# Layer 0 of a two-layer attention kernel: row-tile transposes two heads at a time, full-width normalisation, and new orders of work on every engine

## The chip, the cores and the metric

One core of a Trainium2 chip runs the whole program. The metric is the device time of one execution in microseconds (us), taken as the median of several executions. The engines are named as the profile names them: PE (TensorE matmuls), PEld (its weight loads), DVE (VectorE), ACT (ScalarE), POOL (GpSimd) and SP (SyncE, which here only issues transfers).

## What is computed

The image `x` has 128 channels and 256 x 256 places. Two layers follow each other, each `x = x + attention(group_norm(x))`. Layer 0, the one that is changed, reads cut to what matters:

```python
x = (pair_rep - mu) * rsqrt(var + EPS) * ln_w + ln_b      # pair_rep is group_norm(x); one mean and variance
q, k, v, g = proj(wq), proj(wk), proj(wv), sigmoid(proj(wg_w) + wg_b)     # 4 heads of 64 channels
scores = einsum('bhcij,bhcik->bhijk', q, k) / 8 + bias[:, :, None]        # for each image row i: 256 x 256 a head
a = softmax(scores, axis=-1)
o = g * einsum('bhijk,bhcik->bhcij', a, v)
return einsum('oc,bcij->boij', wrep_w, o) + wrep_b                         # and x is added outside
```

Layer 1 is attention of the same kind over the other axis with 8 heads of 32 channels; the change does not touch it.

## The kernel before, in words

The program runs in four stages: a first pass over the image for the statistics (to about 415 us of the profile), `layer0` (to about 2765 us), the statistics of its result, and `layer1`. All operands are float32; projections are made of three matmuls each (`matmul_split`: high times high, low times high, high times low part, L124 to L126).

`layer0` works on pairs of image rows, 128 of them. A pair is `p`; its rows are `r` = 0 and 1, its heads `h` = 0 to 3, and a `chunk` is two heads. Each engine has its own list of work for one pair, written out by hand in a function `pair`; `has(1)`, `has(2)`, `has(3)` in it mean that the step is done for the pair one, two or three further on, so each list is a software pipeline. Four pairs stand unrolled in a loop. The tables `NORMALISED`, `DIVIDED` and so on say at which place of its engine's list a step stands, and give the semaphore count to wait for.

The steps of a pair:

- SP loads `l_x`, `l_ln_w` and `l_ln_b` of pair p + 4 after it has stored the result of pair p (`store_and_load`). It starts when `y_ready` says that `residual` (DVE) of pair p is done, because `residual` is the last reader of the image buffer that the load overwrites. POOL waits for all three loads at once (`loaded`).
- POOL normalises (`normalise`, parts 0 to 5: subtract mean, times rstd, times `ln_w`, plus `ln_b`, high part, low part). Before, each part is one instruction for each row of 256 elements. I call part 0 n0, and so on.
- PE makes queries, keys, values and gates; ACT and DVE take them out of two PSUM banks, `b_r`, that all of these and the outputs share. PE makes scores (`scores`, L904), DVE adds the bias and finds the maximum (`biased`, L1158), ACT takes the exponent (L1066), DVE the reciprocal of the sum (`inverse`), POOL multiplies (`divide`, L739, two instructions a head).
- PE transposes the probabilities (`transposes`, L957): before, one head at a time, four transposes of 128 x 128 into one of the two banks `b_t`; ACT takes out the even heads (L1105), DVE the odd ones (L1184).
- PE multiplies with the values (`attend`, L995), DVE gates and splits (L1192, L1198), PE makes the output projection (`project_out`, with `wrep_t`), DVE adds the image (`residual`, L1206).

Layer 1 already holds the row-tile form of transposes (L1494): the two halves of 64 queries are transposed by themselves, 64 x 128 to 128 x 64, into the two banks of `m.turned`, two heads (16 transposes) a group.

Of the kernel before, what the change touches and what calls it, by code (L numbers as in the profile page):

```python
# [20 lines left out]
P = 128  # L21
# [592 lines left out]
def layer0(nc, m, x, ln_w, ln_b, x1, stats, pair_bias):  # L614
# [11 lines left out]
    NORMALISED = Turns(PAIRS, [((1, 0), 3), ((0, 0), 3), ((0, 1), 3), ((1, 1), 3), ((0, 2), 3), ((1, 2), 3), ((1, 3), 3), ((0, 3), 3), ((0, 4), 3), ((1, 4), 3), ((1, 5), 3), ((0, 5), 3)])  # L626
    DIVIDED = Turns(PAIRS, [((0, 0), 1), ((0, 3), 1), ((1, 0), 1), ((1, 1), 1), ((0, 2), 2), ((1, 3), 1), ((1, 2), 1), ((0, 1), 2)])
    QUERIES = Turns(PAIRS, [(1, 2), (0, 3)])
    KEYS = Turns(PAIRS, [(0, 3), (1, 3)])
    GATES = Turns(PAIRS, [(1, 1), (0, 2)])  # L630
    VALUES = Turns(PAIRS, [(0, 2), (1, 2)])
    SCORES = Turns(PAIRS, [((0, 1), 2), ((0, 0), 2), ((1, 0), 2), ((1, 1), 2)])
    TURNED = Turns(PAIRS, [((1, 1), 0), ((1, 3), 0), ((1, 2), 0), ((0, 1), 1), ((0, 2), 1), ((0, 0), 1), ((0, 3), 1), ((1, 0), 1)])
    ATTENDED = Turns(PAIRS, [(0, 0), (1, 0)])
    QUERIES_HIGH = Turns(PAIRS, [(1, 2), (0, 3)])
    KEYS_HIGH = Turns(PAIRS, [(0, 3), (1, 3)])
    GATES_OUT = Turns(PAIRS, [(1, 1), (0, 2)])
    VALUES_OUT = Turns(PAIRS, [(0, 2), (1, 2)])
    OUTPUT_HIGH = Turns(PAIRS, [(0, 0), (1, 0)])
    EXPS = Turns(PAIRS, [((0, 3), 1), ((0, 0), 1), ((1, 0), 1), ((1, 3), 1), ((1, 1), 1), ((1, 2), 1), ((0, 2), 2), ((0, 1), 2)])  # L640
    TURNED_OUT_ACT = Turns(PAIRS, [((1, 0), 0), ((1, 2), 0), ((0, 2), 1), ((0, 0), 1)])
    TURNED_OUT_DVE = Turns(PAIRS, [((1, 3), 0), ((0, 1), 1), ((0, 3), 1), ((1, 1), 1)])
    QUERIES_LOW = Turns(PAIRS, [(1, 2), (0, 3)])
    KEYS_LOW = Turns(PAIRS, [(0, 3), (1, 3)])
    BIASED = Turns(PAIRS, [((1, 0), 1), ((1, 3), 1), ((1, 2), 1), ((1, 1), 1), ((0, 2), 2), ((0, 1), 2), ((0, 3), 2), ((0, 0), 2)])
    INVERSES = Turns(PAIRS, [((0, 0), 1), ((1, 1), 1), ((0, 3), 1), ((1, 0), 1), ((1, 3), 1), ((1, 2), 1), ((0, 2), 2), ((0, 1), 2)])
    GATED = Turns(PAIRS, [(0, 0), (1, 0)])
    OUTPUT_LOW = Turns(PAIRS, [(0, 0), (1, 0)])
    R_BANK = {("AV", 0): 0, ("AV", 1): 1, ("G", 0): 0, ("G", 1): 0, ("K", 0): 1, ("K", 1): 0, "OUT": 0, ("Q", 0): 1, ("Q", 1): 1, ("V", 0): 1, ("V", 1): 1}
    T_BANK = {(0, 0): 0, (0, 1): 1, (0, 2): 0, (0, 3): 1, (1, 0): 0, (1, 1): 1, (1, 2): 0, (1, 3): 1}  # L650
    with ExitStack() as ctx:
# [21 lines left out]
        b_r, b_s, b_t = m.psum[0:2], m.psum[2:6], m.psum[6:8]  # L673
# [14 lines left out]
        def turned_out(engine, p, r, *heads):  # L688

            odd = heads[0] % 2  # L690
            wait(engine, t_ready[odd], (TURNED_OUT_ACT, TURNED_OUT_DVE)[odd].count(p, *((r, h) for h in heads)))

        @block.sync
        def _(sp):
# [3 lines left out]
            def load_weights(p, i):  # L698
                at = bass.ds(ROWS * p, ROWS)
                wait(sp, xn_step, NORMALISED.count(p - 2, (0, 3), (1, 3)))  # L700
                sp.dma_start(wt[:, i % 2], ln_w[:, at, :]).then_inc(loaded[i], 16)
                sp.dma_start(bt[:, i % 2], ln_b[:, at, :]).then_inc(loaded[i], 16)
# [29 lines left out]
        def _(pool):  # L732
# [9 lines left out]
            def normalise(t, k, r, part):  # L742

                p, i, tt = UNROLL * t + k, k % BUFS, t + k // UNROLL
                whole, high, low = xf[:, r], xn[0][:, k % 2, r], xn[1][:, k % 2, r]
# [5 lines left out]
                pool.wait_ge(xn_step, NORMALISED.count(p, (r, part - 1)))  # L751
                if part == 1:
                    nc.gpsimd.tensor_tensor(whole, whole, m.rstd[:], ALU.mult).then_inc(xn_step, 1)
                elif part == 2:
                    nc.gpsimd.tensor_tensor(whole, whole, wt[:, k % 2, r], ALU.mult).then_inc(xn_step, 1)
                elif part == 3:
                    nc.gpsimd.tensor_tensor(whole, whole, bt[:, k % 2, r], ALU.add).then_inc(xn_step, 1)
                elif part == 4:
# [3 lines left out]
                    wait(pool, v_mm, VALUES.count(p - 2, r))  # L762
# [5 lines left out]
            def pair(t, k, has):  # L768
                if has(3):
                    normalise(t, k + 3, 1, 0)  # L770
                    normalise(t, k + 3, 0, 0)
                    normalise(t, k + 3, 0, 1)
                if has(1):
                    divide(t, k + 1, 0, 0)
                if has(3):
                    normalise(t, k + 3, 1, 1)
                    normalise(t, k + 3, 0, 2)
                    normalise(t, k + 3, 1, 2)
                    normalise(t, k + 3, 1, 3)
                    normalise(t, k + 3, 0, 3)  # L780
                    normalise(t, k + 3, 0, 4)
                    normalise(t, k + 3, 1, 4)
                    normalise(t, k + 3, 1, 5)
                    normalise(t, k + 3, 0, 5)
                if has(1):
                    divide(t, k + 1, 0, 3)
                    divide(t, k + 1, 1, 0)
                    divide(t, k + 1, 1, 1)
                if has(2):
                    divide(t, k + 2, 0, 2)  # L790
                if has(1):
                    divide(t, k + 1, 1, 3)
                    divide(t, k + 1, 1, 2)
                if has(2):
                    divide(t, k + 2, 0, 1)
# [3 lines left out]
        def _(pe):  # L799
# [6 lines left out]
            def queries(t, k, j):  # L806

                p = UNROLL * t + k
                pe.wait_ge(xn_step, NORMALISED.count(p, (0, 5), (1, 5)))
                if j == 0:  # L810
                    bank = 1
                    if exists(p - 1):
                        pe.wait_ge(v_ready, VALUES_OUT.count(p - 1, 1))
                    elif exists(p - 3):
                        pe.wait_ge(o_ready, GATED.count(p - 3, 1))
                else:
                    bank = 1
                    if exists(p):
                        pe.wait_ge(k_ready, KEYS_LOW.count(p, 0))
                    elif exists(p - 1):  # L820
                        pe.wait_ge(v_ready, VALUES_OUT.count(p - 1, 1))
                    elif exists(p - 3):
                        pe.wait_ge(o_ready, GATED.count(p - 3, 1))
                both_rows(b_r[bank], [w[:, 0, j] for w in m.wqk], k).then_inc(q_mm, 1)

            def keys(t, k, j):

                p = UNROLL * t + k
                pe.wait_ge(xn_step, NORMALISED.count(p, (0, 5), (1, 5)))
                if j == 0:  # L830
                    bank = 1
                    if exists(p):
# [1039 lines left out]
```

## Time and profile before

| | |
|---|---|
| median of 3 runs | 4658.87 us (4652.19 to 4661.58) |
| the profiled execution itself | 4655.87 us |
| its span, first to last instruction | 4654.1 us |
| busy share over the span | PE 95%, PEld 76%, DVE 83%, ACT 80%, POOL 78% |
| mean granted TensorE clock | 0.973 of full speed |

The share of an engine is the time in which at least one of its instructions ran. Shares are means over stages with different limits, so layer 0 is read by itself below. In the timelines each row is a run of instructions that follow each other: the start of the first, the time from there to the end of the last, engine, line, operation, and in brackets how long the engine sat idle before it and for whom. Matmuls overlap, so what a group costs PE is the distance from its start to the next group's start, and not its duration.

### The profile page before, as it was taken

What the parts mean: (1) busy time and instruction counts of PE and PEld (TensorE: products, weight loads), DVE (VectorE), ACT (ScalarE), POOL (GpSimd) and SP (SyncE); (2) the same over time, 40 slices, a digit from 0 to 9 for tenths busy, and PEclk for the clock granted to TensorE, in tenths of its full rate; (3) what the DMA queues carried; (4) which work ended last, traced back from release to release, by engine and by line L of the source; (5) the groups of instructions that cost most, each with busy time, mean ns of one, the idle gap of its engine ahead of it and who ended that gap; (6) DMA issues with size and microseconds to landing.
All of it is one profiled execution on the core that took longest, in us unless ns stands there. A gap on an engine that the chain in (4) does not pass through costs nothing. (4 is left out here: it accounts for less than half of the span.)

```text
span 4654.1 us, 156931 instructions
## 1 busy us (share of the span) xinstructions
PE 4429.2 (95%) x47159; PEld 3529.1 (76%) x47159; DVE 3867.1 (83%) x12844; ACT 3707.1 (80%) x11384; POOL 3621.2 (78%) x6054
## 2 busy tenths in 40 slices
PE   5666999999999999999999989999999999999998
PEld 1224777777777777777777768888888888888887
DVE  5443888889888998889888978888888888888887
ACT  2225888888888888888888868888888888888886
POOL 3443888898888888888888847777777777777776
PEclk7778999999999999999999989999999999999999
DMA  9996111111111111111111111111111111111111
GB/s 354 355 352 230 56 55 63 54 63 55 61 57 58 60 55 62 54 63 54 63 54 63 54 48 47 57 54 54 54 54 54 54 54 54 54 57 56 56 54 36
DMA packets 237493, 383.62 MB, mean 82 GB/s; under 512 B 18804, under 2 KB 156664, under 8 KB 225016
## 3 DMA queue, kind: packets, MB, share of 16 engines
q1 hardware_dynamic: 237304, 381.64, 24.3%
q8 instruction: 53, 0.87, 0.1%
q14 instruction: 136, 1.11, 0.1%
HBM read 309.22 MB, written 72.35 MB: 82 GB/s over the span
## 5 line engine op out<-in xcount | busy, mean ns | idle before, releaser
L1772 POOL TENSOR_SCALAR l_probs<-l_probs,l_inv 128x256 f32<-128x256 f32 x2048 | 949.3, 486 | 430.2 <-DVE l_inv L1673 429.6
L739 POOL TENSOR_SCALAR l_probs<-l_probs,l_inv 128x256 f32<-128x256 f32 x2048 | 942.6, 482 | 103.4 <-DVE l_inv L1166 103.1
L1574 ACT ACTIVATE l_probs<-bank,l_neg_max 128x256 f32<-128x256 f32 x2048 | 945.8, 488 | 91.8 <-DVE l_neg_max L1667 89.6
L1066 ACT ACTIVATE l_probs<-l_probs,l_neg_max 128x256 f32<-128x256 f32 x2048 | 1014.1, 499 | 0.4 <-DVE l_neg_max L1158 0.3
L1158 DVE CUSTOM_DVE_ANT_0 l_probs<-bank,bias 128x256 f32<-128x256 f32 x2048 | 743.1, 419 | 4.0 <-PE bank L904 2.5
L1683 DVE TENSOR_TENSOR l_probs_t<-bank,bias 128x512 f32<-128x512 f32 x1024 | 659.2, 686 | 70.5 <-PE bank L1494 65.2
L1667 DVE TENSOR_REDUCE l_neg_max<-bank 128x2 f32<-128x512 f32 x1024 | 661.1, 678 | 2.5 <-PE bank L1478 2.5
L957 PE MATMUL bank<-ident,l_probs 128*128 128x128 f32 x4096 | 614.9, 278 | 0.3 <-ACT l_probs_t L1105 0.3
L957 PEld LDWEIGHTS bank<-ident,l_probs 128*128 128x128 f32 x4096 | 467.0, 141 | 136.3 <-issue 49.8
L995 PE MATMUL bank<-l_probs_t,l_v 128*64 128x256 f32 x4096 | 498.5, 385 | 0.7 <-ACT l_probs_t L1105 0.7
L1574 ACT ACTIVATION_READ_ACCUMULATOR l_probs<-bank,l_neg_max 128x1 f32 x2048 | 449.9, 220 | 0.0
L995 PEld LDWEIGHTS bank<-l_probs_t,l_v 128*64 128x64 f32 x4096 | 271.3, 136 | 180.0 <-issue 68.2
L1066 ACT ACTIVATION_READ_ACCUMULATOR l_probs<-l_probs,l_neg_max 128x1 f32 x2048 | 390.9, 191 | 0.0
L1494 PEld LDWEIGHTS bank<-ident,l_probs 64*128 64x128 f32 x8192 | 293.4, 138 | 109.2 <-issue 58.6
L1494 PE MATMUL bank<-ident,l_probs 64*128 64x64 f32 x8192 | 363.4, 228 | 5.6 <-DVE l_probs_t L1683 2.9
L1184 DVE COPY l_probs_t<-bank 128x512 f32<-128x512 f32 x512 | 349.3, 682 | 1.4 <-PE bank L957 1.2
L1074 ACT ACTIVATE l_q_high<-bank 128x512 fp32r<-128x512 f32 x256 | 153.2, 599 | 241.5 <-PE bank L126 241.5
L904 PE MATMUL bank<-l_k_high,l_q_high 64*128 64x256 f32 x2048 | 316.5, 306 | 0.3 <-DVE l_neg_max L1158 0.3
L576 POOL TENSOR_TENSOR fp_ln_w<-fp_x,fp_ln_w 128x2048 f32<-128x2048 f32 x32 | 144.4, 4512 | 217.2 <-PE bank L465 217.2
L1105 ACT ACTIVATE l_probs_t<-bank 128x512 f32<-128x512 f32 x512 | 300.2, 586 | 6.1 <-PE bank L957 6.1
L749 POOL TENSOR_TENSOR l_xf<-l_x,mean 128x256 f32<-128x256 f32 x256 | 182.6, 735 | 146.3 <-DMA l_ln_b<-in_L_conv_ln_b_dram 146.3
L1673 DVE RECIPROCAL l_inv<-l_total 128x2 f32<-128x2 f32 x1024 | 149.2, 158 | 175.0 <-ACT l_probs L1574 155.6
(207 smaller groups left out, 13753.4 us busy)
## 6 DMA issues: line engine op xcount, KB each, us to landing
fp_x<-in_x_dram SPq DMA_DIRECT2D x32, 1024.0 KB, 5.9
fp_ln_w<-in_L_conv_ln_w_dram SPq DMA_DIRECT2D x32, 1024.0 KB, 8.3
fp_ln_b<-in_L_conv_ln_b_dram SPq DMA_DIRECT2D x32, 1024.0 KB, 10.6
l_x<-in_x_dram SPq DMA_DIRECT2D x128, 256.0 KB, 3.0
l_ln_w<-in_L_conv_ln_w_dram SPq DMA_DIRECT2D x128, 256.0 KB, 3.3
l_ln_b<-in_L_conv_ln_b_dram SPq DMA_DIRECT2D x128, 256.0 KB, 3.5
x<-l_y SPq DMA_DIRECT2D x128, 256.0 KB, 2.0
l_x<-x SPq DMA_DIRECT2D x128, 256.0 KB, 2.9
```

The source lines that it names most:

```text
L739: last = nc.gpsimd.tensor_scalar(probs[:, r, h, c], probs[:, r, h, c], inv[:, r, h, c:c + 1], 1.0, ALU.mult, ALU.mult)
L904: last = nc.tensor.matmul(b_s[2 * chunk + j][:, c * W:(c + 1) * W], q[a][channels, k % 2, chunk, r, c * P:(c + 1) * P], kk_[b][channels, k ...
L957: last = nc.tensor.transpose(b_t[bank][:, kc * W + qc * P:kc * W + (qc + 1) * P], probs[:, r, h, qc, kc * P:(kc + 1) * P], m.ident[:])
L995: last = nc.tensor.matmul(b_r[bank][D0 * j:D0 * (j + 1), chunk * W:(chunk + 1) * W], v[:, k % 2, r, kc, h * D0:(h + 1) * D0], probs_t[:, r ...
L1066: last = nc.scalar.activation(probs[:, r, h, c], probs[:, r, h, c], ACT.Exp, bias=neg_max[:, r, h, c:c + 1], scale=-1.0, accum_out=total[: ...
L1158: last = nc.vector.tensor_tensor_reduce(out=probs[:, r, h, c], in0=b_s[h][:, c * W:(c + 1) * W], in1=m.bias0[:, c, h], scale=-1.0, scalar= ...
L1184: nc.vector.tensor_copy(probs_t[:, r, h], b_t[T_BANK[r, h]][:].rearrange("p (a c) -> p a c", a=KC)).then_inc(t_ready[1], 1)
L1494: last = nc.tensor.transpose(m.turned[:, half, at:at + HALF], probs[rows_of, h, qc, kc * P:(kc + 1) * P], m.ident[rows_of, rows_of])
L1574: last = nc.scalar.activation(probs[:, h, c], b_s[h % 4][:, c * W:(c + 1) * W], ACT.Exp, bias=neg_max[:, h, c:c + 1], accum_out=total[:, h ...
L1667: nc.vector.tensor_reduce(neg_max[:, h], b_s[h % 4][:].rearrange("p (a c) -> p a c", a=KC), AX.X, ALU.max, negate=True).then_inc(max_ready, 1)
L1683: nc.vector.tensor_tensor(of_half(probs_t[:, k % 2, heads]), m.turned[:, half].rearrange("p (x j) -> p x j", j=HALF), of_half(m.bias1[:, h ...
L1772: last = nc.gpsimd.tensor_scalar(probs[:, h, c], probs[:, h, c], inv[:, h, c:c + 1], 1.0, ALU.mult, ALU.mult)
```

## The change

Four things are done in `layer0`:

1. `transposes` works on a chunk (two heads) by row tiles of 64 queries, 16 transposes of 64 x 128, half of them into each bank of `m.turned`. After each group ACT takes out the bank of the first halves and DVE that of the second halves, each 512 elements written with a stride. The next group waits for both (`turned_out`).
2. `normalise` takes both rows in one instruction of 512 elements, six instructions a pair for twelve.
3. The orders of work of PE, ACT, DVE and POOL are new, with the tables and the banks (`R_BANK`) that go with them.
4. The loops of `layer0` (of all engines but DVE, whose list is fully unrolled) are built by `placed.Fori(..., head_slot=...)`, as layer 1's are, which adds a jump ahead of the loop.

The core of the diff:

```diff
-    NORMALISED = Turns(PAIRS, [((1, 0), 3), ((0, 0), 3), ((0, 1), 3), ((1, 1), 3), ((0, 2), 3), ((1, 2), 3), ((1, 3), 3), ((0, 3), 3), ((0, 4), 3), ((1, 4), 3), ((1, 5), 3), ((0, 5), 3)])
+    NORMALISED = Turns(PAIRS, [(0, 2), (1, 2), (2, 2), (3, 2), (4, 2), (5, 2)])
...
-            over_rows(engine, PAIRS, UNROLL, pair, ahead=AHEAD, behind=1, hinted=hinted, stops=stops)
+            over_rows(engine, PAIRS, UNROLL, pair, ahead=AHEAD, behind=1, hinted=hinted, stops=stops, placed=nc)
...
                 if part == 0:
                     pool.wait_ge(loaded[i], 48 * (tt + 1))
-                    wait(pool, xn_step, NORMALISED.count(p - 1, (r, 5)))
-                    nc.gpsimd.tensor_tensor(whole, xt[:, i, r], m.mean[:], ALU.subtract).then_inc(xn_step, 1)
+                    wait(pool, xn_step, NORMALISED.count(p - 1, 5))
+                    nc.gpsimd.tensor_tensor(whole, xt[:, i], of_rows(m.mean[:]), ALU.subtract).then_inc(xn_step, 1)
...
             def pair(t, k, has):
-                if has(3):
-                    normalise(t, k + 3, 1, 0)
-                    normalise(t, k + 3, 0, 0)
-                    normalise(t, k + 3, 0, 1)
-                if has(1):
-                    divide(t, k + 1, 0, 0)
...
+                if has(0):
+                    divide(t, k, 0, 2)
+                if has(2):
+                    normalise(t, k + 2, 0)
+                if has(0):
+                    divide(t, k, 0, 3)
+                if has(2):
+                    normalise(t, k + 2, 1)
+                    normalise(t, k + 2, 2)
+                if has(0):
+                    divide(t, k, 0, 0)
+                if has(2):
+                    normalise(t, k + 2, 3)
+                if has(0):
+                    divide(t, k, 0, 1)
+                    divide(t, k, 1, 2)
+                if has(2):
+                    normalise(t, k + 2, 4)
+                if has(0):
+                    divide(t, k, 1, 3)
+                if has(2):
+                    normalise(t, k + 2, 5)
+                if has(0):
+                    divide(t, k, 1, 1)
+                    divide(t, k, 1, 0)
             pairs(pool, pair)
...
-                for kc in range(KC):
-                    for qc in range(KC):
-                        last = nc.tensor.transpose(b_t[bank][:, kc * W + qc * P:kc * W + (qc + 1) * P], probs[:, r, h, qc, kc * P:(kc + 1) * P], m.ident[:])
+                pe.nop(nofuse=True)
+                for h in (2 * chunk, 2 * chunk + 1):
+                    for kc in range(KC):
+                        for qc in range(KC):
+                            for half in range(2):
+                                rows_of = slice(half * HALF, (half + 1) * HALF)
+                                at = ((h % 2 * KC + kc) * KC + qc) * HALF
+                                last = nc.tensor.transpose(m.turned[:, half, at:at + HALF], probs[rows_of, r, h, qc, kc * P:(kc + 1) * P], m.ident[rows_of, rows_of])
...
-                nc.vector.tensor_copy(probs_t[:, r, h], b_t[T_BANK[r, h]][:].rearrange("p (a c) -> p a c", a=KC)).then_inc(t_ready[1], 1)
+                of_half = lambda of: of.rearrange("p h a (c b j) -> p (h a c) b j", b=2, j=HALF)[:, :, 1]
+                nc.vector.tensor_copy(of_half(probs_t[:, r, 2 * chunk:2 * chunk + 2]), m.turned[:, 1].rearrange("p (x j) -> p x j", j=HALF)).then_inc(t_ready[1], 1)
```

PE's new list for one pair, in the names of the functions, is: transposes(k; row 1, chunk 1), keys(k+2; 1), queries(k+2; 0), scores(k+1; row 1, chunk 0), transposes(k; 1, 0), keys(k+2; 0), attend(k; row 0), queries(k+2; 1), transposes(k+1; 0, 1), attend(k; 1), scores(k+2; 0, 1), gates(k+2; 0), values(k+2; 0), scores(k+2; 0, 0), scores(k+2; 1, 1), transposes(k+1; 0, 0), values(k+2; 1), project_out(k), gates(k+2; 1). DVE's new list has `residual(k)` as its last step, after the DVE half of transposes(k+1; 0, 0).

POOL, ahead of the loop, where a pair's list begins before the change. The `l_probs` rows are divides; the first two are the last divide of the pair before, and `loaded0` is the semaphore of the three loads:

```order
L739 TENSOR_SCALAR l_probs<-l_probs,l_inv 128x256 [waits l0_inv_ready]
L739 TENSOR_SCALAR l_probs<-l_probs,l_inv 128x256
L749 TENSOR_TENSOR l_xf<-l_x,mean 128x256 [waits l0_xn_step,l0_loaded0] x2
L753 TENSOR_TENSOR l_xf<-l_xf,rstd 128x256 [waits l0_xn_step]
L739 TENSOR_SCALAR l_probs<-l_probs,l_inv 128x256 [waits l0_inv_ready]
```

The same engine and place after the change, from the divide of row 0, head 2:

```order
L738 TENSOR_SCALAR l_probs<-l_probs,l_inv 128x256 [waits l0_inv_ready]
L738 TENSOR_SCALAR l_probs<-l_probs,l_inv 128x256
L749 TENSOR_TENSOR l_xf<-l_x,mean 128x512 [waits l0_xn_step,l0_loaded2]
L738 TENSOR_SCALAR l_probs<-l_probs,l_inv 128x256 [waits l0_inv_ready]
L738 TENSOR_SCALAR l_probs<-l_probs,l_inv 128x256
L753 TENSOR_TENSOR l_xf<-l_xf,rstd 128x512 [waits l0_xn_step]
L755 TENSOR_TENSOR l_xf<-l_xf,l_ln_w 128x512 [waits l0_xn_step]
```

n0 with its wait for the loads now stands between the divide of head 2 and that of head 3 of row 0, the two heads of one group of transposes.

PE before the change, in the loop, where the first transposes of the next pair stand ahead of attend(k; 1):

```order
L126 MATMUL bank<-l_xn_high,wg_t_low 128x512
L910 REGISTER_ALU
L37 REGISTER_ALU [waits l0_p_ready]
L957 MATMUL bank<-ident,l_probs 128x128 [waits l0_t_ready1]
L957 MATMUL bank<-ident,l_probs 128x128 x3
L995 MATMUL bank<-l_probs_t,l_v 64x256 [waits l0_v_ready,l0_t_ready1,l0_t_ready0]
L995 MATMUL bank<-l_probs_t,l_v 64x256 x7
```

And after (`l0_p_ready` counts divides, `l0_t_ready0` and `l0_t_ready1` what ACT and DVE took out):

```order
L126 MATMUL bank<-l_xn_high,wqk_low 128x512
L37 REGISTER_ALU [waits l0_p_ready]
L908 MATMUL bank<-ident,l_probs 128x64 [waits l0_t_ready0,l0_t_ready1]
L908 MATMUL bank<-ident,l_probs 128x64 x15
L934 MATMUL bank<-l_probs_t,l_v 64x256 [waits l0_v_ready,l0_o_ready,l0_t_ready1,l0_t_ready0]
L934 MATMUL bank<-l_probs_t,l_v 64x256 x7
```

Where the first transposes of a pair took one head (head 1) and stood behind gates, they now take heads 2 and 3 and stand behind queries, still ahead of attend(k; 1) and of `project_out`.

## Rows read from the trace of the kernel before

**Rows 1.** Busy time by stretch: PE, PEld, DVE, ACT, POOL, PE clock, DMA share, GB/s
```profile
1000.00:1500.00 500.00, 500.00 (x4121) 391.25 (x4117) 446.68 (x1728) 433.32 (x1281) 446.80 (x779) 1.00 0.18 59
3000.00:3500.00 500.00, 500.00 (x7243) 434.49 (x7242) 435.05 (x939) 424.39 (x1426) 387.36 (x663) 1.00 0.18 55
```

**Rows 2.** Timeline of PE in layer 0, one pair and the next one's output projection
```profile
1503.01 1.95 PE L995 MATMUL bank<-l_probs_t,l_v 128*64 128x256 f32 x16
1504.88 0.39 PE L904 MATMUL bank<-l_k_high,l_q_high 64*128 64x256 f32 x2
...
1506.51 0.66 PE L957 MATMUL bank<-ident,l_probs 128*128 128x128 f32 x4
1506.92 0.36 PE L124 MATMUL bank<-wv_t_high,l_xn_high 128*128 128x256 f32 x1
...
1507.71 0.40 PE L124 MATMUL bank<-l_o_high,wrep_t_high 128*128 128x512 f32 x1
...
1508.88 0.39 PE L126 MATMUL bank<-l_o_high,wrep_t_low 128*128 128x512 f32 x1
...
1510.61 0.48 PE L124 MATMUL bank<-l_xn_high,wg_t_high 128*128 128x512 f32 x1
...
1511.39 0.60 PE L957 MATMUL bank<-ident,l_probs 128*128 128x128 f32 x4
...
1526.87 0.39 PE L126 MATMUL bank<-l_o_high,wrep_t_low 128*128 128x512 f32 x1
```

**Rows 3.** Waits from 500 to 2600 us: total, times, longest
```profile
POOL l_xf L749 <- DMA l_ln_b<-in_L_conv_ln_b_dram: 79.4, 117, 1.6
```

**Rows 4.** Groups by line: shapes, count, busy us, mean ns of one, idle before
```profile
L957 PE MATMUL bank<-ident,l_probs 128*128 128x128 f32 x4096 | 614.9, 278 | 0.3 <-ACT l_probs_t L1105 0.3
L1494 PE MATMUL bank<-ident,l_probs 64*128 64x64 f32 x8192 | 363.4, 228 | 5.6 <-DVE l_probs_t L1683 2.9 <-POOL l_probs L1772 2.5 <-issue 0.2
L1184 DVE COPY l_probs_t<-bank 128x512 f32<-128x512 f32 x512 | 349.3, 682 | 1.4 <-PE bank L957 1.2
L1683 DVE TENSOR_TENSOR l_probs_t<-bank,bias 128x512 f32<-128x512 f32 x1024 | 659.2, 686 | 70.5 <-PE bank L1494 65.2
L1105 ACT ACTIVATE l_probs_t<-bank 128x512 f32<-128x512 f32 x512 | 300.2, 586 | 6.1 <-PE bank L957 6.1
```

**Rows 5.** Timeline of PE in layer 1: a group of row-tile transposes
```profile
3510.26 0.71 PE L1494 MATMUL bank<-ident,l_probs 64*128 64x64 f32 x16
3510.90 1.93 PE L1513 MATMUL bank<-l_probs_t,l_v 128*32 128x256 f32 x32
```

**Rows 6.** Timeline of POOL in layer 0: divides, then n0 of both rows
```profile
1508.42 6.42 POOL L739 TENSOR_SCALAR l_probs<-l_probs,l_inv 128x256 f32<-128x256 f32 x14
1515.36 1.43 POOL L749 TENSOR_TENSOR l_xf<-l_x,mean 128x256 f32<-128x256 f32 x2 [0.52 <-DMA l_ln_b<-in_L_conv_ln_b_dram]
```

**Rows 7.** Timeline of POOL in layer 1: an instruction of 512 elements
```profile
3504.27 1.31 POOL L1765 TENSOR_TENSOR l_o_low<-l_o,l_o_high 128x512 fp32r<-128x512 f32 x1
3505.54 2.77 POOL L1772 TENSOR_SCALAR l_probs<-l_probs,l_inv 128x256 f32<-128x256 f32 x6
```

**Rows 8.** Timeline of DVE: the residual of the pair of rows 2
```profile
1509.32 0.75 DVE L1206 SCALAR_TENSOR_TENSOR l_y<-bank,wrep_b,l_x 128x512 f32<-128x512 f32 x1 [0.32 <-PE bank L126]
```

**Rows 9.** Timeline of SP: the transfers that this residual sets off
```profile
1510.29 0.35 SPq L718 DMA_DIRECT2D x<-l_y  x1
...
1511.80 0.38 SPq L702 DMA_DIRECT2D l_ln_b<-in_L_conv_ln_b_dram  x1
```

**Rows 10.** Timeline of POOL and, in rows 11, of PE, which waits for it
```profile
462.98 1.41 POOL L766 TENSOR_TENSOR l_xn_low<-l_xf,l_xn_high 128x256 fp32r<-128x256 f32 x2
```

**Rows 11.** Timeline of PE, first projection after a wait for POOL
```profile
464.44 0.79 PE L124 MATMUL bank<-l_xn_high,wqk_high 128*128 128x512 f32 x1 [2.55 <-POOL l_xn_low L766]
```

**Rows 12.** All uses of tile l_ln_b, 1500 to 1600 us
```profile
L757 POOL TENSOR_TENSOR l_xf<-l_xf,l_ln_b x12: 729/958/1197, 1503.4 to 1594.3; 128x256 f32<-128x256 f32 x12
...
DMA to landing us min/median/max: 3.3/3.4/4.4
```

More of the change, by code:

```diff
@@ L641, in layer0 @@
[L641 to L646, printed above, removed]
@@ L867, in values @@
                 for c in range(KC):
[L868 removed]
+                    last = matmul_split(nc, b_r[R_BANK["V", r]][:, c * W:(c + 1) * W], [x_[:, k % 2, r, c * P:(c + 1) * P] for x_ in xn], [w[:] for w in m.wv_t])
                 last.then_inc(v_mm, 1)
@@ L1011, in project_out @@
                 for c in range(HC):
-                    last = matmul_split(nc, b_r[bank][:], [w[:, c, :] for w in m.wrep_t], [part[:, c].rearrange("p r k -> p (r k)") for part in o_parts],
+                    last = matmul_split(nc, b_r[R_BANK["OUT"]][:], [w[:, c, :] for w in m.wrep_t], [part[:, c].rearrange("p r k -> p (r k)") for part in o_parts],
                                         start=c == 0, stop=c == HC - 1)
@@ L1019, in pair @@
                 if has(2):
-                    queries(t, k + 2, 1)
+                    keys(t, k + 2, 1)
+                    queries(t, k + 2, 0)
+                if has(1):
+                    scores(t, k + 1, 1, 0)
+                if has(0):
+                    transposes(t, k, 1, 0)
+                if has(2):
+                    keys(t, k + 2, 0)
                 if has(0):
                     attend(t, k, 0)
-                    transposes(t, k, 1, 3)
                 if has(2):
-                    values(t, k + 2, 0)
-                if has(0):
-                    transposes(t, k, 1, 2)
+                    queries(t, k + 2, 1)
                 if has(1):
-                    gates(t, k + 1, 1)
                     transposes(t, k + 1, 0, 1)
@@ L1034, in pair @@
                     scores(t, k + 2, 0, 1)
+                    gates(t, k + 2, 0)
+                    values(t, k + 2, 0)
                     scores(t, k + 2, 0, 0)
+                    scores(t, k + 2, 1, 1)
                 if has(1):
-                    transposes(t, k + 1, 0, 2)
+                    transposes(t, k + 1, 0, 0)
                 if has(2):
@@ L1041, in pair @@
                     project_out(t, k)
-                if has(3):
-                    queries(t, k + 3, 0)
-                if has(1):
-                    transposes(t, k + 1, 0, 0)
-                    transposes(t, k + 1, 0, 3)
-                if has(2):
-                    gates(t, k + 2, 0)
-                if has(1):
-                    transposes(t, k + 1, 1, 0)
-                if has(3):
-                    keys(t, k + 3, 0)
-                    keys(t, k + 3, 1)
-                if has(2):
-                    scores(t, k + 2, 1, 0)
-                    scores(t, k + 2, 1, 1)
+                if has(2):
+                    gates(t, k + 2, 1)
             pairs(pe, pair)
@@ L1288, in pair @@
                 if has(1):
-                    transposed_out(t, k + 1, 1, 1)
+                    output_low(t, k + 1, 1)
+                if has(2):
+                    inverse(t, k + 2, 1, 3)
+                if has(3):
+                    biased(t, k + 3, 0, 1)
+                if has(2):
+                    transposed_out(t, k + 2, 0, 0)
+                if has(1):
+                    residual(t, k + 1)
             pairs(dve, pair, stops=range(1, ITERATIONS - 1))
```

398 lines of the change are left out of this document (159 added, 239 removed).

## The prediction, made before the changed kernel ran

> **What bounds the kernel now.** I read the busy time by stretch first [rows 1]. In a middle stretch of layer 0 PE is busy 500.00 of 500 us at full clock, while DVE, ACT and POOL have 447, 433 and 447. PE's stream of matmuls is the bound, and what the others do matters only where it makes PE wait. Then the timeline of PE [rows 2]: the last matmul of one output projection starts at 1508.88 and that of the next pair's at 1526.87, so a pair of rows takes 17.99 us and layer 0 has 128 of them. The list of waits shows one thing more that matters below [rows 3]: POOL waits for the loads once a pair, 79.4 us in 117 waits, 0.68 each. Today nobody on PE notices.
>
> **The transposes.** The change replaces four transposes a head by sixteen row-tile ones for two heads. By busy time the old form has 614.9 us and its counterpart in layer 1, of the same amount of data, 363.4 [rows 4], which looks like a gain of 251 us. That is too much: matmuls overlap, and busy time counts their tails. What PE pays is the distance from start to start. A group of sixteen in layer 1 takes 3510.26 to 3510.90, 0.64 us [rows 5]; an old group of one head takes 1506.51 to 1506.92, 0.41 [rows 2], so two heads 0.82 and their switches twice. I therefore build the new list of PE from start-to-start costs. From rows 2: attend 1.87 (1503.01 to 1504.88); two scores 1.63 (1504.88 to 1506.51), of which about 0.20 are two switches between a full array and 64-row matmuls, so one alone 0.91; values after a transpose 0.79 (1506.92 to 1507.71), without the switch 0.71; six matmuls of 512 columns of the output projection 1.17 from first to last start, so 0.234 each and a projection 0.70; a projection behind a switch 0.78 (1510.61 to 1511.39). A switch is thus about 0.09.
>
> I take the last matmul of `project_out` as zero and cut the list at transposes(k+1; 0, 1), which I call T.
> - From zero to T: the rest of that matmul 0.23, gates 0.70, transposes 0.73 with the switch ahead, keys 0.78, queries 0.70, scores 0.91 with 0.09 ahead, transposes 0.64, keys 0.78, 0.09, attend 1.87, queries 0.78, 0.09: 8.39.
> - From T to the next zero: T 0.64, attend 1.87, scores 0.91, gates 0.78, values 0.71, 0.09, two scores 1.63, transposes 0.64, values 0.79, output 1.17: 9.23. If no switch is paid between scores and transposes, which both use 64 rows (no row shows that pair), 9.14.
>
> With nothing to wait for, a pair would take 17.62, or 0.37 less than now: 127 periods, 47 us.
>
> **The loop that the new order closes.** T needs the divides of heads 2 and 3 of row 0. POOL's list now has n0 of the pair two further on between these two divides, and n0 waits for that pair's loads. Those loads are set off by the residual of the pair four before it, whose output projection is the one at my zero. So each pair goes: output projection, residual, loads, n0, divide of head 3, T, and on to the next output projection. The times:
> - zero to residual: 1508.88 to 1509.32 [rows 2, 8], 0.44.
> - residual to n0: 1509.32 to 1515.36 [rows 6, 8], 6.04. In between SP issues the store at 1510.29 and the last load at 1511.80 [rows 9], and that lands 3.4 later [rows 12]. This pair's n0 waited 0.52 where the mean is 0.68 [rows 3, 6], so the mean is 0.16 more: 6.20.
> - n0 of 512 elements: 3504.27 to 3505.54, 1.27 [rows 7]. Two of 256 take 1.43 now [rows 6], the upper bound.
> - two divides: 14 take 6.42 [rows 6], so 0.46 each and 0.94 to the end of the second.
> - POOL's end to PE's start: 464.39 to 464.44, 0.05 [rows 10, 11].
>
> T starts at 0.44 + 6.20 + 1.27 + 0.94 + 0.05 = 8.90, not at 8.39: PE waits 0.51 us a pair. The period is 8.90 + 9.14 to 9.23, so 18.04 to 18.13. I take 18.08, against 17.99: +0.095 over 127 periods, **+12 us**. The gain of the transposes is there, and the wait eats it.
>
> **The other parts.** POOL's six long instructions save it at least 0.16 each (1.27 for 1.43) on five of the six kinds; POOL is busy 16.1 us of a period (446.80 of 500) and its only place on the path is the stretch above, counted. The copies out of PSUM stay four on ACT and four on DVE a pair. A strided write on DVE costs 686 ns in layer 1 against 682 [rows 4]: nothing. On ACT no row shows it: between 586 ns as now and DVE's 686 I take 586; the cover is ACT's idle 2.4 us a pair (433 of 500), and without it 0.4 a pair. The transposes now share one pair of banks, so a group waits until both engines have emptied it; the two nearest groups have keys, queries and scores between them, 2.4 us, and the copies need 0.7 and a signal. Cover gone, the excess would be paid in full. DVE, 16.1 busy of 18.1, has two more orders to keep: adding its new list up step by step behind the PE times above I find no step of PE that comes closer than about 0.6 us to what it needs. The loop heads cost nothing that PE shows now (no idle in 500 us); POOL's have its idle as cover, 1.9 a pair. Filling and draining the pipeline (three pairs of lead before and after) I hold equal, within 5 us. Layer 1 is untouched.
>
> The sum is made on the profiled execution, 4655.87 us, 3.0 below the median of the runs, so the forecast is 4658.9 + 12 = **4671 us**.
>
> **Rivals.**
> - *Faster: the loads are there in time.* If n0 can start 0.51 earlier, PE never waits and the period is 17.62: 47 us less, 4612. Against it: the last load's issue to landing is 3.3 at the least [rows 12], and POOL stood waiting for it in 117 pairs [rows 3]. It decides at a path from residual to n0 of 5.69 or less, and would also come if T to zero is overestimated, though then only by as much. The Trainium skill (DMA: Bandwidth & Descriptors, Anatomy of one DMA) fits a transfer with 2.0 us and bytes over 436 GB/s, which for these 256 KB is an estimate of 2.6 us; by it n0 would start 0.8 earlier and this rival would hold. The trace disagrees with its 3.4 us, taken with three other transfers in flight.
> - *Slower: POOL's stretch is itself stretched.* The same instruction of 256 elements, n3, takes from 729 to 1197 ns [rows 12]; about 0.45 comes on top in some. If n0 or the divide behind it catches that each pair, the period is 18.53 and the kernel 69 us slower, 4728. For it: DVE's new order moves its work against POOL's. Against: n0 today takes 1.43 for two, without the excess [rows 6]. The Trainium skill (GPSIMD Engine Reference, Key points) has POOL sharing its SBUF interfaces with DVE and contending with DVE instructions that read two SBUF inputs; DVE's only large one, the low part of the output, falls 1 us or more behind n0 by my addition.
> - *No change.* The loop's bounds (18.04 to 18.13) and my reading error of some 0.1 touch 17.99. Then the order merely swaps PE's work for a wait of the same length. Its chance is inside the loop's.
> - *The shared transposing banks.* T then waits for ACT or DVE; the slack above is 1.5 us, so ACT must be that late. It would cost what exceeds it, say 0.3 a pair, 38 us, ending at 4709 with the loop.
>
> **How the numbers follow.** I give the loop (a period within 0.15 of 18.08) 0.62, the faster rival 0.20, the stretched POOL 0.09, the banks or another late engine 0.09. A measurement of this kernel can tell 0.2%, 9 us. The loop's case reaches from -7 to +31 us: 0.35 of its 0.62 above +9 and 0.26 within, 0.01 below. Slower: 0.35 and most of both slow rivals (0.13 of 0.18), 0.48. Same: 0.29. Faster: 0.23. The range runs from the faster rival's 4612 to 4709, rounded outwards a little on the low side because that rival holds the most of the rest: 4609 to 4709. The likeliest case's own range is 4652 to 4690.
>
> **What would show it.** PE idle about 0.5 us once a pair in layer 0, all of it in front of transposes (L908) and given to POOL's divide (L738); PE busy about 486 of 500; POOL's n0 (L749) waiting for the load of `l_ln_b`, now longer; n0 near 1.3 us; a period of 18.0 to 18.1 between residuals; sixteen transposes (L908) in 0.64 us from start to start. I am wrong if PE shows no wait at T, or if its waits are for DVE or ACT.

## The result and the profile after

| | before | after |
|---|---|---|
| median | 4655.38 us (4647.79 to 4661.58) | 4670.51 us (4665.28 to 4678.24) |
| ratio to before, 95% interval | 1 | 1.0033 [1.0026, 1.0040] |
| span of the profiled execution | 4654.1 us | 4668.5 us |

The change costs 15 us, 0.33%. The busy time by stretch shows where: in layer 0 PE is no longer busy all the time, and in layer 1 nothing moved. The columns are those of [rows 1].

```profile
1000.00:1500.00 500.00, 483.27 (x4982) 362.79 (x4978) 449.04 (x1715) 431.16 (x1271) 411.68 (x610) 1.00 0.17 57
3000.00:3500.00 500.00, 499.96 (x7241) 434.36 (x7240) 434.65 (x938) 423.37 (x1423) 385.02 (x661) 1.00 0.18 55
```

The waits of the changed kernel from 500 to 2600 us (total, times, longest) name who makes PE idle. PE waits once a pair, 0.66 us, for POOL's divide; POOL waits once a pair for the last load, 1.46 us where it was 0.68 [rows 3].

```profile
POOL l_probs L738 <- DVE l_inv L1097: 202.8, 140, 3.6
POOL l_xf L749 <- DMA l_ln_b<-in_L_conv_ln_b_dram: 167.6, 115, 2.2
PE bank L908 <- POOL l_probs L738: 75.6, 115, 1.4
```

One turn of the loop, read across engines. DVE's residual, and SP's transfers that it sets off:

```profile
1516.87 0.75 DVE L1138 SCALAR_TENSOR_TENSOR l_y<-bank,wrep_b,l_x 128x512 f32<-128x512 f32 x1 [0.82 <-PE bank L126]
```
```profile
1517.84 0.35 SPq L717 DMA_DIRECT2D x<-l_y  x1
1518.40 0.33 SPq L695 DMA_DIRECT2D l_x<-in_x_dram  x1
...
1519.35 0.38 SPq L701 DMA_DIRECT2D l_ln_b<-in_L_conv_ln_b_dram  x1
```

POOL's n0, waiting for the last of them, and the divide behind it:

```profile
1522.85 1.28 POOL L749 TENSOR_TENSOR l_xf<-l_x,mean 128x512 f32<-128x512 f32 x1 [1.26 <-DMA l_ln_b<-in_L_conv_ln_b_dram]
1524.11 0.93 POOL L738 TENSOR_SCALAR l_probs<-l_probs,l_inv 128x256 f32<-128x256 f32 x2
```

PE, from T of one pair over the last matmul of the output projection to T of the next (in brackets the idle time before it):

```profile
1507.32 0.71 PE L908 MATMUL bank<-ident,l_probs 64*128 64x64 f32 x16 [0.78 <-POOL l_probs L738]
1507.96 1.95 PE L934 MATMUL bank<-l_probs_t,l_v 128*64 128x256 f32 x16
...
1516.43 0.40 PE L126 MATMUL bank<-l_o_high,wrep_t_low 128*128 128x512 f32 x1
...
1517.45 0.71 PE L908 MATMUL bank<-ident,l_probs 64*128 64x64 f32 x16
...
1525.28 0.71 PE L908 MATMUL bank<-ident,l_probs 64*128 64x64 f32 x16 [0.46 <-POOL l_probs L738]
```

From T to zero are 9.11 us, from zero to the next T 8.85. Here zero is the last matmul of the output projection and T the first transposes of the next pair, as in the prediction. Over 22 pairs (1000 to 1400 us) the loop has these means: residual to n0 6.14, n0 to T 2.43, T to the next residual 9.55, together a period of 18.12.

### The profile page after: what moved, and what is told of

The parts are those of the page before. It is cut to its first block and busy times, and to the rows that moved or that the text cites. A ratio compares the mean times of both kernels' runs of the same rounds, so it can differ in the third digit from the quotient of the medians.

```text
span 4668.5 us, 162870 instructions
## 1 busy us (share of the span) xinstructions
PE 4365.1 (94%) x51255; PEld 3406.0 (73%) x51255; DVE 3896.7 (83%) x12844; ACT 3710.6 (79%) x11384; POOL 3463.4 (74%) x5286
## 5 line engine op out<-in xcount | busy, mean ns | idle before, releaser
L1089 DVE CUSTOM_DVE_ANT_0 l_probs<-bank,bias 128x256 f32<-128x256 f32 x2048 | 780.7, 418 | 71.6 <-PE bank L879 49.1
L908 PEld LDWEIGHTS bank<-ident,l_probs 64*128 64x128 f32 x8192 | 308.7, 138 | 181.9 <-issue 181.9
L908 PE MATMUL bank<-ident,l_probs 64*128 64x64 f32 x8192 | 350.3, 225 | 82.8 <-POOL l_probs L738 79.8
L1434 PEld LDWEIGHTS bank<-ident,l_probs 64*128 64x128 f32 x8192 | 293.7, 138 | 109.1 <-issue 58.6
L1434 PE MATMUL bank<-ident,l_probs 64*128 64x64 f32 x8192 | 363.8, 229 | 5.5 <-DVE l_probs_t L1623 2.9
L749 POOL TENSOR_TENSOR l_xf<-l_x,mean 128x512 f32<-128x512 f32 x128 | 164.2, 1283 | 239.0 <-DMA l_ln_b<-in_L_conv_ln_b_dram 238.9
L879 PE MATMUL bank<-l_k_high,l_q_high 64*128 64x256 f32 x2048 | 329.3, 318 | 2.8 <-DVE l_q_low L1102 2.5
L124 PE MATMUL bank<-l_xn_high,w_qk_high 128*128 128x256 f32 x1024 | 291.2, 284 | 2.5 <-ACT l_gate L1563 1.2
```

Of the source, the lines that this page charges most:

```text
L124: nc.tensor.matmul(out, lh, rh, start=start, stop=False)
L908: last = nc.tensor.transpose(m.turned[:, half, at:at + HALF], probs[rows_of, r, h, qc, kc * P:(kc + 1) * P], m.ident[rows_of, rows_of])
L1089: last = nc.vector.tensor_tensor_reduce(out=probs[:, r, h, c], in0=b_s[h][:, c * W:(c + 1) * W], in1=m.bias0[:, c, h], scale=-1.0, scalar= ...
L1434: last = nc.tensor.transpose(m.turned[:, half, at:at + HALF], probs[rows_of, h, qc, kc * P:(kc + 1) * P], m.ident[rows_of, rows_of])
```

## The experiments

Every ratio is to the kernel before, with its 95% interval, and the microseconds are medians. The first four separate the loop from the price of the transposes.

**n0 behind both divides.** In POOL's `pair`:

```
     divide(t, k, 0, 2)
-    normalise(t, k + 2, 0)
     divide(t, k, 0, 3)
+    normalise(t, k + 2, 0)
     normalise(t, k + 2, 1)
```

> Only POOL's order is changed: n0 stands behind the divide of head 3 of row 0 and no longer between the divides of heads 2 and 3. Theory (the loop output projection, residual, loads, n0, divide, transposes): the wait in front of the first transposes goes, the period falls from the 18.12 us of the changed kernel to PE's own 17.4, that is 127 x 0.7 = 90 us less than the changed kernel and 75 less than the kernel before: about 4580, ratio to before 0.984. Rival (PE waits because ACT and DVE empty the shared transposing banks late, or because the row tiles are slower in this place): nothing changes, 4670, ratio 1.003.

Measured: 4622.91 us, ratio 0.9927 [0.9913, 0.9940]. The wait for the load is out of the path (0.7 us in 3 waits over 2100 us), the kernel now beats the one before, but nearly half of the expected gain is missing: the period is 17.78, not 17.4. It is found further down.

**The loads ahead.** In SP's `store_and_load`, where `more` stands for the condition that there is a pair p + 4:

```
+    if more:
+        load_weights(p + BUFS, i)
     sp.wait_ge(y_ready, p + 1)
     sp.nop(nofuse=True)
-    sp.dma_start(x1[...], y[...])
-    if more:
-        load_image(p + BUFS, i)
-        load_weights(p + BUFS, i)
+    if more:
+        load_image(p + BUFS, i)
+    sp.dma_start(x1[...], y[...])
```

> Only SP's order is changed: the two weight loads are issued ahead of the wait for the residual, and the image load ahead of the store. Theory: the last load is issued about 1.5 us sooner after the residual and only one load is left in the path, so n0 can start near 4.2 us behind the residual where it started at 6.14; the wait in front of the first transposes goes and the period is again 17.4: about 4580, ratio to before 0.984. Rival (the order of divides and n0 costs POOL time whatever the loads do, or the banks): 4650 to 4670.

Measured: 4582.17 us, ratio 0.9842 [0.9829, 0.9855]. PE is full again in layer 0, now at 17.43 us a pair:

```profile
1000.00:1500.00 500.00, 500.00 (x5167) 375.36 (x5167) 456.25 (x1785) 449.09 (x1319) 429.49 (x632) 1.00 0.20 61
```

So the loop cost 88 us, and the transposes with their new order, without it, gain 73.

**n0 in two instructions**, one a row:

```
-    nc.gpsimd.tensor_tensor(whole, xt[:, i], of_rows(m.mean[:]), ALU.subtract).then_inc(xn_step, 1)
+    for r in range(ROWS):
+        last = nc.gpsimd.tensor_tensor(xf[:, r], xt[:, i, r], m.mean[:], ALU.subtract)
+    last.then_inc(xn_step, 1)
```

> n0 is again two instructions of 256 elements, nothing else. Theory: n0 lies in the loop, and two of 256 take 1.43 us where one of 512 takes 1.27, so each period grows by 0.16: 127 x 0.16 = 20 us more than the changed kernel, 4690, ratio to before 1.0075. Rival (n0 is not on the path): POOL has 3 us idle a pair, no change, ratio 1.003.

Measured: 4681.88 us, ratio 1.0057 [1.0044, 1.0071]. The direction holds: what is added between the load and T lengthens the period (18.20 against 18.12 over the same stretch). Its size is about half of what was expected, 11 us of 20. The stretch from n0 to T grew nearly as expected, by 0.14 us, but the one from the residual to n0 shrank by 0.06: the last load landed 3.4 us after its issue in the median and not 3.5. Why it lands sooner is left open.

**Full transposes**, eight of 128x128 a group, one head's to each bank, and copies without a stride:

```
-    for half in range(2):
-        rows_of = slice(half * HALF, (half + 1) * HALF)
-        at = ((h % 2 * KC + kc) * KC + qc) * HALF
-        last = nc.tensor.transpose(m.turned[:, half, at:at + HALF], probs[rows_of, r, h, qc, ...], m.ident[rows_of, rows_of])
+    at = kc * W + qc * P
+    last = nc.tensor.transpose(m.turned[:, h % 2, at:at + P], probs[:, r, h, qc, ...], m.ident[:])
...
```

> The changed kernel with the old transposes: eight of 128 x 128 a group, one head into each of the two banks, taken out without a stride. Theory: a group costs 0.79 us from start to start where the row tiles cost 0.64 (eight full transposes in the kernel before), and only the two groups behind the wait count, 0.3 a pair less about 0.1 for switches: a period of 18.3, 20 to 35 us more than the changed kernel, 4690 to 4705. Rival (the row tiles themselves or the strided copies made the kernel slow): as before or faster, ratio 1.000 or under.

Measured: 4752.73 us, ratio 1.0211 [1.0197, 1.0225], much more than any theory gave. Two things are mixed in it: the groups cost PE more, and the loop is still there (POOL waits 150.1 us in 111 waits for the load). The expected path holds and its price doesn't: from the residual to T nothing changed, and from T to the next residual are 0.68 us more, 0.36 at T and 0.27 at the group ahead of values, where 0.15 each was expected. The next run takes the loop away:

**Full transposes with the loads ahead**, both edits above together.

> The loads ahead of the store, and the transposes as eight full 128x128 ones a group, one head's to each bank. It prices the row tiles where PE is the bound. Theory A (PE pays start to start): with full transposes alone the groups took 1.00, 0.85, 0.79 and 0.85 us against 0.64, 0.58, 0.64 and 0.58 of the row tiles, 1.05 more a pair; PE's own list is 17.43 + 1.05 = 18.48 and with the loads early nothing waits: 17.99 before, so +0.49 a pair, +62 us, ratio 1.0135, 4717 us. Theory B (the 18.80 us of full transposes alone is itself PE's list, the 0.3 beyond 18.48 being no wait for loads): 4753 us, ratio 1.021.

Measured: 4701.45 us, ratio 1.0106 [1.0091, 1.0122], nearest to theory A, 16 us below it. PE is full (500.00 of 500), the period 18.39. One group and its neighbour:

```profile
1509.94 1.04 PE L908 MATMUL bank<-ident,l_probs 128*128 128x128 f32 x8
1510.74 0.48 PE L124 MATMUL bank<-l_xn_high,wqk_high 128*128 128x512 f32 x1
```

0.80 from start to start, where sixteen row tiles take 0.64. Where PE is the bound, the row tiles are worth 18.39 - 17.43 = 0.96 us a pair; 4701 - 4582, about 120 us, in the whole kernel. The new order by itself is no gain: with full transposes and nothing waiting it takes 18.39 where the kernel before took 17.99. And 4753 against 4701 says that the loop costs some 50 us even on this slower list.

**The kernel before with the loads ahead**, SP's order alone.

> The kernel before with SP's order alone changed (weights of the next image ahead of the wait for the residual, the store behind the loads). Theory A (the loads are no part of the path of the kernel before, PE is busy 500 of 500 there): no change, ratio 0.999 to 1.001, with POOL's 0.68 us wait a pair gone. Rival (the loads already cost the kernel before something that busy time hides): up to 0.5% faster, ratio 0.995 or less; then the gain of the loads ahead on the changed kernel is not an interplay with its new order.

Measured: 4654.12 us, ratio 0.9999 [0.9990, 1.0008]. The loads were hidden before; the change brought them onto the path.

**Only the store behind the loads.** This and the next run ask what in the loads' chain matters, SP's order or the bytes.

```
-    sp.dma_start(x1[...], y[...])
     if more:
         load_image(p + BUFS, i)
         load_weights(p + BUFS, i)
+    sp.dma_start(x1[...], y[...])
```

> The changed kernel with only the store moved behind the three loads; the weights are still set off by the residual. One issue slot of SP, 0.56 us in the trace (store at 1517.84, image at 1518.40), leaves the path from residual to n0. Theory A (a loop over residual, SP's issues, landing, n0, divide, T): the period falls by the same 0.53 to 0.56 from 18.12, to 17.58, as long as it stays above PE's own list of 17.43: about -67 us against the changed kernel, ratio 0.989, 4604 us, and POOL's wait for l_ln_b stays about as long as it was while PE's wait nearly goes. Rival (what matters is the landing time under four transfers in flight, which the store shares whatever its place): less than half of it, ratio 0.996 or above, 4636 us or more.

Measured: 4661.14 us, ratio 1.0009 [1.0000, 1.0018]. Theory A fell: some 10 us against the changed kernel instead of 67. The issue moved as planned, the last load goes out 1.94 us after the residual instead of 2.49, but it lands later. The transfers of the changed kernel (KB each, median from issue to landing):

```profile
l_ln_w<-in_L_conv_ln_w_dram SPq DMA_DIRECT2D x116, 256.0 KB, 3.3
l_ln_b<-in_L_conv_ln_b_dram SPq DMA_DIRECT2D x116, 256.0 KB, 3.5
x<-l_y SPq DMA_DIRECT2D x115, 256.0 KB, 2.0
l_x<-in_x_dram SPq DMA_DIRECT2D x115, 256.0 KB, 3.0
```

and with the store last:

```profile
l_x<-in_x_dram SPq DMA_DIRECT2D x116, 256.0 KB, 2.7
l_ln_w<-in_L_conv_ln_w_dram SPq DMA_DIRECT2D x116, 256.0 KB, 3.0
l_ln_b<-in_L_conv_ln_b_dram SPq DMA_DIRECT2D x116, 256.0 KB, 4.0
x<-l_y SPq DMA_DIRECT2D x116, 256.0 KB, 4.0
```

The last load lands 0.5 later after its issue, which eats nearly all of the 0.55 won. I read this as four transfers that share the way, of which the store takes its share wherever it stands; no run counts the shares. n0 starts 5.98 after the residual instead of 6.14, and the period falls from 18.12 to 18.01.

**Only the weights ahead**: the loads of the weights stand ahead of the wait for the residual, and behind it the store comes first and the image second.

> The changed kernel with only the two loads of the weights moved ahead of the wait for the residual; the store still stands ahead of the load of the image. Theory A (the loop is closed by the bytes that four transfers move after the residual, 1 MB, and not by SP's issue slots): with half of them gone the image lands 0.97 + 0.56 + 3.0 = 4.5 us after the residual, against 6.1 for n0 now, so nothing waits: ratio 0.984, 4582 us, the same as with the store moved too. Theory B (the store's place is what gained, 0.55 us of 0.69): about a quarter of that gain only, ratio 0.999.

Measured: 4580.58 us, ratio 0.9850 [0.9835, 0.9865], the same as with the store moved too. Theory A's time came out and theory B fell, but theory A's reason, half of the bytes gone from behind the residual, did not. DVE's residual and SP's transfers in this kernel:

```profile
1506.98 0.75 DVE L1140 SCALAR_TENSOR_TENSOR l_y<-bank,wrep_b,l_x 128x512 f32<-128x512 f32 x1 [0.82 <-PE bank L126]
```
```profile
1507.95 0.35 SPq L720 DMA_DIRECT2D x<-l_y  x1
1508.40 0.38 SPq L695 DMA_DIRECT2D l_x<-in_x_dram  x1
1509.35 0.34 SPq L700 DMA_DIRECT2D l_ln_w<-in_L_conv_ln_w_dram  x1
1509.78 0.38 SPq L701 DMA_DIRECT2D l_ln_b<-in_L_conv_ln_b_dram  x1
```
```profile
l_x<-in_x_dram SPq DMA_DIRECT2D x120, 256.0 KB, 3.0
```

Four transfers, 1 MB, are still issued behind each residual, within 1.83 us of each other. Only the two of the weights are now those of the next pair, whose n0 comes a pair's time later. This pair's n0 waits for the image alone, which goes out 1.42 us after the residual and lands 3.0 later in the median, at 4.4 where the last load had landed at 6.0. So n0 waits 3.0 us in 2100. What closed the loop is that n0 stood for the last transfer of the burst; a smaller burst was not tried.

**Both edits together**, n0 later and the loads ahead, goes for the missing part of the first run.

> Both edits together: the loads issued ahead of the store, and n0 moved behind the divide of head 3 in POOL's order. Theory A (two causes: the loop over the loads, and a clash of POOL with DVE that POOL's order sets): with n0 behind both divides the trace of the kernel with that edit alone shows no DMA wait left on POOL, and DVE's low part of the output at 1.18 us mean where it is 0.73 with the loads first; that clash depends on POOL's order and not on the loads, so this kernel stays at the 17.78 us period of the one with n0 later: ratio 0.993, 4623 us, values(k+2, 0) waiting some 0.2 to 0.3 us on PE for DVE's gated output. Theory B (only the loads mattered, and n0 later merely hid a part of their lateness): both together reach PE's own list, 17.43 us a pair, ratio 0.984, 4582 us.

Measured: 4623.23 us, ratio 0.9932 [0.9918, 0.9945], the same as n0 later alone. Adding this edit to the loads ahead loses 41 us, so something other than the loads holds PE up. The waits don't name it: PE's busy time counts the tails of its matmuls and covers 499.47 of 500 us. PE's timeline of the kernel with n0 later shows the step behind the gates, and DVE's and POOL's what it waited for. PE:

```profile
1503.44 0.40 PE L126 MATMUL bank<-l_xn_high,wg_t_low 128*128 128x512 f32 x1
1503.85 0.36 PE L124 MATMUL bank<-wv_t_high,l_xn_high 128*128 128x256 f32 x1
```

That is 0.41 from start to start, and 0.23 with the loads ahead (0.49 in the next pair), and the matmul behind it takes 0.08 more. In the shorter periods, of 17.70, this is all that PE loses; in those of 17.90 it loses 0.2 more at the output projection. DVE:

```profile
1500.80 1.71 DVE L1128 TENSOR_TENSOR l_o_low<-l_o,l_o_high 128x512 fp32r<-128x512 f32 x1
1502.43 0.68 DVE L1114 COPY l_probs_t<-bank 128x512 f32<-128x512 f32 x1
1503.03 0.67 DVE L1122 SCALAR_TENSOR_TENSOR l_o<-l_gate,bank 128x512 f32<-128x512 f32 x1
```

POOL:

```profile
1500.68 1.28 POOL L755 TENSOR_TENSOR l_xf<-l_xf,l_ln_w 128x512 f32<-128x512 f32 x1
1501.94 1.36 POOL L738 TENSOR_SCALAR l_probs<-l_probs,l_inv 128x256 f32<-128x256 f32 x2
```

`values(k+2, 0)` reuse the bank that `gated` reads (line 1122, done at 1503.70); in front of it stands the low part (line 1128), which takes 1.71 us here and 0.62 where POOL runs nothing beside it. It started 0.12 after POOL's n2 and ended at 1502.51, 0.55 after n2's end. In all 23 pairs from 1000 to 1400 us it ends 0.54 to 0.56 behind it. With the loads ahead, n2 has only 0.24 left when the low part starts (line 1132), and it takes 0.78:

```profile
1501.57 0.78 DVE L1132 TENSOR_TENSOR l_o_low<-l_o,l_o_high 128x512 fp32r<-128x512 f32 x1
```

**A divide between them.** If n2 and the low part exclude each other, n2 has only to start later. n0 stays behind both divides, and SP's order is that of the changed kernel:

```
     normalise(t, k + 2, 1)
-    normalise(t, k + 2, 2)
     divide(t, k, 0, 0)
+    normalise(t, k + 2, 2)
     normalise(t, k + 2, 3)
```

> The kernel with n0 behind the divide of head 3, and now the divide of head 0 of row 0 ahead of n2 where it stood behind it; SP's order is that of the changed kernel. Theory A (POOL's n2 and DVE's low part of the output exclude each other): in the trace with n0 later the low part starts 0.12 us after n2 (1500.80 and 1500.68) and ends 0.55 after n2's end, 1.7 us long, so the gated output behind it comes 0.9 late and values(k+2, 0) wait for it. With the divide there instead, n2 starts some 0.9 later, behind the low part: the low part falls to 0.7 to 0.9, PE waits for nothing, the period goes from 17.78 to 17.43, ratio 0.984, 4582 us. Theory B (any POOL instruction holds the low part up as much, or the values wait for something else): the ratio stays 0.993, 4623 us, or falls by less than a third of the distance.

Measured: 4589.42 us, ratio 0.9871 [0.9856, 0.9886]: by exchanging n2 and a divide two thirds of what was missing come back (0.9927 to 0.9871, where 0.9842 would be all). The period over the same stretch is 17.54: 15 of the 23 pairs take 17.43 and 8 take 17.74. In those 8 the low part of the other row takes 0.97 us (0.78 to 0.80 in the 15) and ends 0.54 behind POOL's n4, and PE loses 0.3 us at the output projection, which needs it. The low part's mean falls from 1178 to 812 ns, and PE's waits over 2100 us are 1.1 us in all.

**The loop heads.** The changed kernel without its `placed=nc` in layer 0:

> The changed kernel with the loops of layer 0 placed as before, without the new argument for the loop heads. If the heads are hidden on every engine, as PE's trace without idle time said: no change against the changed kernel, 4668 to 4674 us, ratio 1.003. Rival (the heads of POOL or SP stand on the loop over the loads, once in four pairs): up to 0.3 us in each of 32 iterations, 10 us, to 4680 us, ratio 1.0055.

Measured: 4867.43 us, ratio 1.0469 [1.0455, 1.0484]. Both theories fell; it is 197 us slower than the changed kernel. ACT's waits from 500 to 2600 us show idle time that no other engine ends, 26 times each, once in four pairs:

```profile
ACT l_k_high L1013 <- issue: 99.1, 26, 4.2
...
ACT l_probs_t L1039 <- issue: 56.7, 26, 2.4
```

and its timeline one of these places, the head of the loop:

```profile
1550.09 0.69 ACT L1031 ACTIVATE l_gate<-bank,wg_b_half 128x512 f32<-128x512 f32 x1 [0.49 <-PE bank L126]
1552.93 0.60 ACT L1039 ACTIVATE l_probs_t<-bank 128x512 f32<-128x512 f32 x1 [2.15 <-issue]
1557.76 0.60 ACT L1013 ACTIVATE l_k_high<-bank 128x512 fp32r<-128x512 f32 x1 [4.23 <-issue]
```

2.15 and 4.23 are 6.4 us. Over the whole of layer 0 ACT stands so in 29 of its 30 turns of the loop, 173.5 us in all, 6.0 a turn. This profiled execution took 4852.28 us, 182 more than that of the changed kernel, so that is nearly all of the loss. The granted clock was 0.96 from 1000 to 1500 us, where the changed kernel had 1.00; what that adds was not separated. The queue of instruction transfers moves 279 packets over the whole execution here:

```profile
q14 instruction: 279, 2.29, 0.2%
```

and 138 in the changed kernel:

```profile
q14 instruction: 138, 1.13, 0.1%
```

That ACT stands for its instructions at the head is read from these two; it was not measured by itself.

**The kernel before with `placed=nc`.**

> The kernel before with the argument for the loop heads of layer 0 added and nothing else. In its trace no engine shows idle time without a releaser at a loop head, PE is busy 500 of 500, and the queue of instruction transfers moves 136 packets, as the changed kernel's 138. Theory A (what the argument is worth depends on where the instructions of a stream happen to lie: the changed kernel without it moves 279 such packets and ScalarE stands 2.15 and 4.23 us at each loop head; the kernel before happens to be spared): no change, ratio 0.999 to 1.001, still about 136 packets. Theory B (the argument gives every kernel of this kind something, or takes it): a gain of 0.3% or more, or, if the pinned place is worse than the one that it has by chance, ScalarE stands at its loop heads and it is some per cent slower.

Measured: 4658.54 us, ratio 1.0008 [0.9999, 1.0017], 138 packets. The kernel before needed nothing there.

## Why the prediction came out, point by point

The forecast was +12 us (4671), the result +15 (4670.5). That the two times agree within 1 us is partly luck: the kernel before had its median at 4655.4 over 20 executions and not at 4658.9, and the step was 3 us larger. The mechanism was that of the text, and the experiments bear it out: take away the loads' lateness and the loss turns into a gain, which the kernel before does not show.

- **PE's own list.** Predicted 8.39 from zero to T and 9.14 to 9.23 from T to zero. Measured with nothing waiting (loads ahead): T at 1500.20, zero at 1509.31, T at 1517.63, so 9.11 and 8.32, in sum 17.43 for 17.62. The lower bound of the second part was right, no switch is paid between scores and transposes; the first was 0.07 too long, as it holds that pair too and was charged the switch (scores and the transposes behind them 1.55, measured 1.40; its other terms were 0.08 short in sum). The sixteen transposes took 0.64, and 0.58 behind scores. For the faster rival this means 4582 us and not 4612.
- **The loop.** Residual to n0 6.14 (predicted 6.20). n0 1.28 (1.27). Two divides 0.93 (0.94). POOL's end to PE's start was the term that was mis-sized: 0.24 (1525.04 to 1525.28), not 0.05; the row from which it was taken [rows 10, 11] is another hand-over. Period 18.12 (18.08), wait 0.66 (0.51), PE busy 483 of 500 (486). The errors of list and hand-over go against each other in the period.
- **The faster rival** fell for the reason given, the last load's landing (3.3 at the least, median 3.5). The Trainium skill (DMA: Bandwidth & Descriptors, Anatomy of one DMA) has its fit of 2.0 us and bytes over 436 GB/s, an estimate of 2.6 us for 256 KB, for transfers that GpSimd issues. SP issues these, and the trace does not agree: the store, first of its four, took 2.0 in the median and the loads 3.0 to 3.5. The rival's condition, n0 within 5.69 of the residual, was met by letting n0 wait for the second transfer of the burst (4.4), and not by taking one out from in front of the last (5.98).
- **The stretched POOL.** n0 and the divide were not stretched, as argued. But n2 was: 1604 ns in the mean, beside a low part of 896. It lay off the path here. As soon as n0 moved, it came onto the path by DVE's side, with up to 1 us and not 0.45. The Trainium skill (SBUF — State Buffer, SBUF: two separate sides) calls the port pair of DVE and GpSimd "an **exclusive lock**, not a bandwidth split", taken also by DVE operations with two SBUF inputs. The trace of the kernel with n0 later agrees, with the low part's end 0.54 to 0.56 behind that of POOL's n2 in all of 23 pairs.
- **The banks.** No wait of PE for a copy but one of 0.8 us in 2100.
- **The loop heads** were costed at nothing, and this step looked at the wrong thing. That PE shows no idle time in the kernel before says that its own heads are hidden. It says nothing of where the new stream's heads would fall without the argument: 197 us slower, with ACT standing. That the term came out right is luck as far as the reasoning goes, since the change includes the argument.
- **The other parts** (POOL's long instructions behind n0, ACT's strided copy) show no wait on the path of the changed kernel; the copy's mean is 588 ns, at the low end of its bounds. Of the full-width normalisation only n0 was taken out by itself.

## To carry to other kernels

A faster list of the bounding engine is worth what the next loop around it leaves: write that loop down, engine by engine, and look at what it waits for before counting a gain (here 73 us were there, and 88 went to the wait). If a burst of transfers closes the loop, ask which of them the waiting step needs and which of those need not wait for what sets off the burst: issued a turn ahead, they are there in time (4581 us here), while an order that leaves a needed load near the end of the burst gains little (4661). After a change of order look at each pair of POOL and DVE instructions that start together, and at the loop heads of every engine, since both can cost more than the edit itself.

The quickest kernels here are the changed one with the weights' loads ahead, 4580.58 us, ratio 0.9850 [0.9835, 0.9865], and with the store moved too, 0.9842 [0.9829, 0.9855]; the two can't be told apart.

## What the hardware showed beyond expectation

- A DVE `tensor_tensor` over two SBUF operands and a POOL `tensor_tensor` do not run side by side here: DVE's takes 0.62 us alone and 1.71 when it starts 0.12 behind POOL's, and the other way round POOL's 1.28 becomes 1.60 in the mean.
- Where a loop's head lies in the stream can cost 6.4 us a turn on ACT, in one version of a kernel and not in another with the same instructions in its lists.
- Moving one 256 KB transfer from the head of a burst of four to its end, with all four in flight together, moved the start of the step that waits for the last load by only 0.16 us, though that load was issued 0.55 earlier.
